# A four-layer graph network: loads in the order of first use, set-up behind the first products, new step orders, keys of graph 0 stacked from ScalarE's queue

## The chip, the cores and the metric

The kernel runs on one core of a Trainium2 chip. The metric is the device time in microseconds; each time given is the median of its runs. A core has five instruction streams, each in order: TensorE (PE, matrix products), VectorE (DVE), ScalarE (ACT), GpSimd (POOL) and SyncE (SP), which here only issues transfers. They meet in semaphores.

## What is computed

For 32 graphs of 256 nodes with 256 features and one shared adjacency, four layers, each with a residual and a norm:

```python
x = _layernorm(x + _L0_gnn_ref(x, adj, Wq, bq, Wk, bk, Wv, bv, Wo, bo))   # 8-head masked attention
x = _layernorm(x + _L1_gnn_ref(x, adj, W, b))                # deg * (x Wi + b) + adj (x Wj)
x = _layernorm(x + _L2_gnn_ref(x, adj, W, a_src, a_dst))     # one-head GAT
x = _layernorm(x + _L3_gnn_ref(x, adj, W_heads, ...))        # 4 GAT heads, a fifth over them, FFN, norm
```

## The kernel before

Each graph passes four streams of steps. **a** is attention: x (split xT into a high and a low fp32r part), q, k, v, eight heads of scores, normalise, turn (transposes), two mixes, out, norm. **b** is layers 1 and 2: x, z, near, norm1, f, scores, turn, mix, out, norm2. **c** is the four heads of layer 3: x, f, f1, four wh, then scores, normalise, turn, mix for each head, and join. **d** is the fifth head, the FFN and two norms. The product with each weight of layers 0, 1 and 3 is made of three fp32r products of high and low parts (lines 448 to 455).

A table written out by hand, TABLE (line 51), gives each step a place on PE, DVE, ACT, POOL and SP in this order. A place is delay x 100 + slot: in iteration i an engine does, in the order of the slots, each step for graph i - delay. The largest delay is 5, so five iterations fill the pipe and five empty it, written out, with a loop between (lines 339 to 351). An engine waits at a step until its semaphores are there, and all that follows on it waits too.

The scores need q and k stacked by head: `stack` (406) makes 12 transfers of 64 KB from SyncE for q and 12 for k, once `aq` and `ak` of DVE (978, 981) have made the low parts. ACT makes the high parts (`high`, 715). `a_scores` of PE (487) waits for q_stacked, k_stacked and v_set.

Set-up before: SP loads xT, x, then nine loads of stage a, six of b, thirteen of c (377 to 390). DVE waits for the nine, makes the mask `neg`, `deg`, the wide bias, then `attn_bias` and the low weights (875 to 889). PE turns the adjacency and makes the bias product (459 to 470) and waits for all of it before `aq`. ACT copies the turned adjacency and the high weights (693 to 698). POOL waits for `attn_bias` (1205). Behind v of graph 0 ACT makes the high parts of w1 and w3, POOL their low parts (1211); `fold_b` (902) follows `ak` on DVE; `fold_u3` (923) goes two reductions at a time behind the scores of graph 0, `fold_u5` (941) behind those of graph 1.

## Time and profile before

| | us |
|---|---|
| median of 3 runs | 1822.84 (1821.69 to 1826.25) |
| profiled execution, its own time | 1828.29 |
| its span, first to last instruction | 1826.5 |
| PE busy | 1691.4 (93%) |
| DVE busy | 1489.5 (82%) |
| ACT busy | 1220.4 (67%) |
| POOL busy | 933.4 (51%) |

Matmuls overlap in the records, each lasting longer than the step to the next, so PE's share says that it had work, not that it was at its peak. Busy time of a window is a union over an engine's instructions. Transfers are issued by a queue and land later; the landing ends the wait of whoever needs them.

### The profile page before, as it was taken

Reading aid. Unit: us, or ns where it says so; the run is one execution under the profiler, and the core shown is the slowest. Engines: PE = TensorE matmul, PEld = TensorE weight load, DVE = VectorE, ACT = ScalarE, POOL = GpSimd, SP = SyncE. Lnnn points to the kernel's source line nnn. Section 1 sums busy time; section 2 is a strip of 40 time slices with the busy share of each in tenths; the row PEclk is TensorE's granted clock in tenths of the full one; section 3 lists DMA queues with packets and bytes.
Section 4 is the critical chain, followed back from the end, with each engine's and each line's share of the span. In section 5 each row is a group of like instructions: output and inputs, shape, how many; then the busy total and the mean of one; then the engine's idle time right before and its main releaser. Section 6 shows DMA issues by size and latency. Waiting matters only on the chain.

```text
span 1826.5 us, 39142 instructions
## 1 busy us (share of the span) xinstructions
PE 1691.4 (93%) x11024; PEld 1476.7 (81%) x11024; DVE 1489.5 (82%) x5056; ACT 1220.4 (67%) x3372; POOL 933.4 (51%) x1647
## 2 busy tenths in 40 slices
PE   2667999999999999999999999999999999998875
PEld 2455888888888888888888889888888888876664
DVE  4435799888888898988888889898888888988763
ACT  2435687777777777777777777777777777854441
POOL 2233555556555555555655555655555555553321
PEclk8668999999999999999999999999999999999996
DMA  6111112221111212222111121222111111100000
GB/s 204 41 47 47 48 47 52 52 52 39 39 41 41 52 46 52 52 52 52 34 40 40 46 52 46 52 52 52 41 40 42 39 50 47 45 13 7 7 6 12
DMA packets 69736, 82.97 MB, mean 45 GB/s; under 512 B 14784, under 2 KB 44864, under 8 KB 69568
## 3 DMA queue, kind: packets, MB, share of 16 engines
q1 hardware_dynamic: 69696, 82.51, 17.6%
q8 instruction: 17, 0.28, 0.1%
q14 instruction: 23, 0.19, 0.0%
HBM read 23.73 MB, written 8.39 MB: 18 GB/s over the span
## 4 chain that ended last, share of the span: by engine, by line
PE 86%; DVE 7%; ACT 2%; issue 2%; SPq 2%; DMA 1%; POOL 0%; DVEq 0%; POOLq 0%; ACTq 0%
PE bk_cm L453 10%; PE bk_cm L532 9%; PE bk_d L444 8%; PE bk_at L437 7%; PE bk_d L633 6%; PE bk_b L444 6%; PE bk_cm L633 6%; PE bk_as L453 5%; PE bk_b L532 5%; PE bk_as L495 4%; PE bk_ao L513 3%; PE bk_ao L444 3%; PE bk_ct L437 3%; PE bk_at L453 3%; PE bk_b L437 1%
## 5 line engine op out<-in xcount | busy, mean ns | idle before, releaser
L1237 POOL TENSOR_SCALAR a_p<-a_p,a_inv 128x256 f32<-128x256 f32 x512 | 258.6, 519 | 293.4 <-DVE a_inv L1002 293.4
L736 ACT ACTIVATE a_p<-a_s,a_max 128x256 f32<-128x256 f32 x512 | 254.7, 502 | 34.0 <-DVE a_max L988 34.0
L988 DVE CUSTOM_DVE_ANT_0 a_s<-bk_as,neg 128x256 f32<-128x256 f32 x512 | 195.6, 419 | 93.7 <-PE bk_as L495 89.3
L1237 POOL TENSOR_SCALAR c_p<-c_p,c_inv 128x256 f32<-128x256 f32 x256 | 144.5, 577 | 243.4 <-DVE c_inv L1108 243.0
L708 ACT ACTIVATE a_pT<-bk_at 128x512 f32<-128x512 f32 x256 | 151.8, 593 | 65.2 <-PE bk_at L437 62.5
L495 PE MATMUL bk_as<-a_ks,a_qs 96*128 96x256 f32 x512 | 133.4, 344 | 47.0 <-DMA a_ks<-a_kl 30.2
L437 PE MATMUL bk_at<-ident,a_p 128*128 128x128 f32 x1024 | 165.0, 285 | 11.0 <-ACT a_pT L708 6.6
L453 PE MATMUL bk_cm<-c_pT_h,wh_h 128*128 128x256 f32 x512 | 159.5, 311 | 10.0 <-DVE c_hT L1117 8.2
L750 ACT ACTIVATE c_p<-c_s,c_nm 128x256 f32<-128x256 f32 x320 | 160.0, 506 | 12.9 <-DVE c_s L1056 7.7
L437 PEld LDWEIGHTS bk_at<-ident,a_p 128*128 128x128 f32 x1024 | 120.2, 144 | 43.2 <-issue 14.4
L1200 POOL TENSOR_TENSOR norm_ve<-norm_mv,eps 128x2 f32<-128x2 f32 x160 | 31.7, 198 | 228.9 <-DVE norm_mv L956 228.9
L453 PE MATMUL bk_cm<-c_pT_l,wh_h 128*128 128x256 f32 x512 | 145.0, 283 | 0.0
L453 PE MATMUL bk_cm<-c_pT_h,wh_l 128*128 128x256 f32 x512 | 145.0, 283 | 0.0
L495 PEld LDWEIGHTS bk_as<-a_ks,a_qs 96*128 96x128 f32 x512 | 92.1, 202 | 60.0 <-issue 33.2
L819 ACT ACTIVATE c_h<-bk_cm 128x258 f32<-128x258 f32 x32 | 12.4, 386 | 184.0 <-PE bk_cm L633 184.0
L1247 POOL TENSOR_SCALAR c_nf<-neg,c_f 128x256 f32<-128x256 f32 x256 | 124.7, 504 | 14.9 <-DVE c_f L1093 14.9
L633 PE MATMUL bk_d<-w,c_hT 128*128 128x258 f32 x512 | 119.5, 386 | 5.5 <-DVE c_hT L1117 5.5
L1202 POOL TENSOR_TENSOR norm_rstd<-norm_ve,minus_half 128x2 f32<-128x2 f32 x160 | 112.2, 702 | 12.5
L807 ACT ACTIVATE c_e<-bk_cm 128x512 f32<-128x512 f32 x128 | 75.2, 587 | 63.2 <-PE bk_cm L453 63.2
L633 PE MATMUL bk_cm<-w,c_hT 128*128 128x258 f32 x512 | 116.8, 380 | 0.0
L1056 DVE SCALAR_TENSOR_TENSOR c_s<-c_s 128x512 f32<-128x512 f32 x160 | 115.6, 722 | 0.0
L633 PEld LDWEIGHTS bk_d<-w,c_hT 128*128 128x128 f32 x512 | 96.2, 193 | 20.2 <-DVE c_hT L1117 7.0
(205 smaller groups left out, 5544.5 us busy)
## 6 DMA issues: line engine op xcount, KB each, us to landing
a_qs<-a_qh SPq DMA_DIRECT2D x256, 64.0 KB, 2.0
a_ks<-a_kh SPq DMA_DIRECT2D x256, 64.0 KB, 2.0
a_xT<-in_xT_dram SPq DMA_DIRECT2D x32, 256.0 KB, 2.9
a_x<-in_x_dram SPq DMA_DIRECT2D x32, 256.0 KB, 2.8
a_qs<-a_ql SPq DMA_DIRECT2D x128, 64.0 KB, 2.0
a_ks<-a_kl SPq DMA_DIRECT2D x128, 64.0 KB, 2.0
out_dram<-c_out SPq DMA_DIRECT2D x32, 256.0 KB, 2.2
c_hT<-in_a_dram SPq DMA_DIRECT2D x1, 1024.0 KB, 9.1
```

Of the source, the lines that this page charges most:

```text
L437: last = pe.transpose(dst[:, c, r * P:(r + 1) * P], src[:, r, c * P:(c + 1) * P], ident[:])
L444: last = pe.matmul(dst[:, m, :], lhsT[:, k, m * P:(m + 1) * P], rhs[:, k, :], start=(k == 0), stop=(k == chunks - 1))
L453: last = pe.matmul(dst[:, m, :], a[:, k, m * P:(m + 1) * P], b[:, k, :], start=(n == 0), stop=(n == 2 * len(pairs) - 1))
L495: last = pe.matmul(bk_as[:, m, :], a_qs[:, h % HG, h // HG, m * P:(m + 1) * P], a_ks[:, h % HG, h // HG, :], start=True, stop=True)
L532: last = pe.matmul(flat, a[:, k, m * P:(m + 1) * P], b[:, k, :, :].rearrange("p a b -> p (a b)"), start=(n == 0), stop=(n == 2 * len(pairs ...
L633: last = pe.matmul(flat, c_hT[:, k, m * P:(m + 1) * P], w5[:, k, :], start=(k == 0), stop=(k == HC - 1))
L708: act.activation(dst, src, ACT.Copy).then_inc(done.sem, 1)
L736: last = act.activation(a_p[:, h % 2, m, :], a_s[:, h % 2, m, :], ACT.Exp, bias=a_max[:, h % 2, m:m + 1], scale=-1.0, accum_out=a_sum[:, h ...
L750: last = act.activation(p[:, m, :], s[:, m, :], ACT.Exp, bias=nm[:, m:m + 1], scale=-1.0, accum_out=total[:, m:m + 1])
L988: last = dve.tensor_tensor_reduce(a_s[:, h % 2, m, :], bk_as[:, m, :], neg[:, m, :], -SCALE, HUGE, ALU.add, ALU.min, a_max[:, h % 2, m:m + 1])
L1237: last = pool.tensor_scalar(p[:, m, :], p[:, m, :], inv[:, m:m + 1], 1.0, ALU.mult, ALU.mult)
L1247: last = pool.tensor_scalar(nf[:, m, :], neg[:, m, :], f1(m), 1.0, ALU.add, ALU.mult)
```

## The change

Loads go out as xT, Wq with bq, Wk with bk, Wv, adjacency with wo, bv and bo, then x, then b's. Three new signals tell of the weights one by one. The loads of stage c leave this list.

PE starts with the q products, which wait for one low weight instead of three; `adj_turn` (adjacency and bias product, into other banks) follows v of graph 0. DVE starts with the low weights; `masks` and `fold_b` follow `ak`, and `attn_bias` is inside `fold_b`. ACT makes the high wq, xT's, then the high wk and wv. Behind v of graph 0 ACT issues the twelve key transfers of graph 0, then makes the high w1 and copies the adjacency; the high w3 follows `a_out`. POOL makes the low w1 behind a's x, the low w3 behind b's x. `fold_u3` goes with the scores of graph 1, `fold_u5` with those of graph 2. For graph 0 SP waits at its k step for the keys to land, and then issues c's loads.

Every order is new. In the new table SP does xT's next load, x's, q and k (before: q, k, x, xT). DVE does norm2 of b before join of c (before: after). On PE, the slots around the first scores are:

```
before: ... c mix 0 | d ffn2 | b turn | c turn 2 || a scores 0 | c mix 1 | a scores 1 | b mix | a scores 2 ...
after:  ... c mix 0 | d ffn2 | b turn | c turn 2 | a scores 0 || b mix | a scores 1 | c mix 1 | a scores 2 ...
before: ... c wh 2 | a k | d mix | c scores 2 | a mix 1 | c turn 0 | a v ...
after:  ... c scores 2 | c wh 2 | a k | a mix 1 | a v | c turn 0 ...
```

The table is cut to some of its lines; on each engine the work of an iteration is the same set of steps.

```diff
@@ -50,88 +50,88 @@
     "a": [
...
-        ("q", 0, 26, 3, 25, None, 0),
-        ("k", 0, 40, 13, 36, None, 1),
-        ("v", 0, 45, None, 41, None, None),
-        ("scores", 0, 100, 27, 101, None, None),
...
+        ("q", 0, 30, 11, 26, None, 2),
+        ("k", 0, 41, 21, 37, None, 3),
+        ("v", 0, 43, None, 41, None, None),
+        ("scores", 0, 55, 31, 100, None, None),
...
     "b": [
-        ("x", 0, 312, 243, 313, 218, None),
...
+        ("x", 0, 309, 246, 308, 221, None),
...
-        ("turn", 0, 354, 326, 351, None, None),
-        ("mix", 0, 403, None, 404, None, None),
...
-        ("norm2", 0, None, 352, None, None, None),
+        ("f", 0, None, 322, 340, 310, None),
+        ("scores", 0, 348, 326, 347, None, None),
+        ("turn", 0, 353, 330, 349, None, None),
+        ("mix", 0, 400, None, 401, None, None),
+        ("out", 0, 404, 341, None, 318, None),
+        ("norm2", 0, None, 356, None, None, None),
...
     "c": [
...
-        ("join", 0, 520, 451, 519, 502, None),
+        ("x", 0, 421, 401, 418, None, None),
...
+        ("join", 0, 518, 458, 519, 500, None),
...
@@ -282,6 +282,7 @@
+        wq_loaded, wk_loaded, wv_loaded = signal("wq_loaded"), signal("wk_loaded"), signal("wv_loaded")
...
@@ -374,20 +375,24 @@
-            loads_a = [(adj_i, rows(adj)), (w_raw[0], rows(Wq)), (bqc[:], bq),
-                       (w_raw[1], rows(Wk)), (bkc[:], bk), (w_raw[2], rows(Wv)),
-                       (wo[:], rows(Wo)), (bvc[:], bv), (bor, wide(bo))]
+            loads_a = [(adj_i, rows(adj)), (wo[:], rows(Wo)), (bvc[:], bv), (bor, wide(bo))]
...
-            sp.dma_start(a_xT[:], graph_rows(xT, 0)).then_inc(xT_loaded.sem, 16)
-            sp.dma_start(a_x[:], graph_rows(x, 0)).then_inc(x_loaded.sem, 16)
-            for sig, loads in ((a_loaded, loads_a), (b_loaded, loads_b), (c_loaded, loads_c)):
+            def load(sig, loads):
...
+            load(xT_loaded, [(a_xT[:], graph_rows(xT, 0))])
+            load(wq_loaded, [(w_raw[0], rows(Wq)), (bqc[:], bq)])
+            load(wk_loaded, [(w_raw[1], rows(Wk)), (bkc[:], bk)])
+            load(wv_loaded, [(w_raw[2], rows(Wv))])
+            load(a_loaded, loads_a)
+            load(x_loaded, [(a_x[:], graph_rows(x, 0))])
+            load(b_loaded, loads_b)
...
@@ -413,6 +418,16 @@
+            def stack_first(stack_keys):
+                def step(g, k):
+                    if not (isinstance(g, int) and g == 0):
+                        stack_keys(g, k)
+                    else:
+                        sp.wait_ge(k_stacked.sem, k_stacked.at(0))
+                        load(c_loaded, loads_c)
+                return step
...
@@ -420,12 +435,12 @@
-                ("a", "k"): stack(a_ks, (a_kh, a_kh, a_kl), kl_set, k_stacked),
+                ("a", "k"): stack_first(stack(a_ks, (a_kh, a_kh, a_kl), kl_set, k_stacked)),
...
-        LOADED = {"a": 9 * 16, "b": 6 * 16, "c": (H3 + 9) * 16}
+        LOADED = {"a": 4 * 16, "b": 6 * 16, "c": (H3 + 9) * 16}
...
@@ -457,18 +472,17 @@
-            pe.wait_ge(adjf_set.sem, 1)
-            turn(bk_at, adj_f).then_inc(adjT_in.sem, 1)
-            pe.wait_ge(bvw_set.sem, 1)
-            for k in range(DC):
-                last = pe.matmul(bk_as[:, 0, :], bv_wide[:, k, :], wo[:, k, :], start=(k == 0), stop=(k == DC - 1))
-            last.then_inc(ab_in.sem, 1)
-            pe.wait_ge(a_loaded.sem, LOADED["a"])
-            pe.wait_ge(adjT_set.sem, 1)
-            pe.wait_ge(ab_set.sem, 1)
-            pe.wait_ge(w_low_set.sem, 3)
...
+            def adj_turn():
+                pe.wait_ge(adjf_set.sem, 1)
+                turn(bk_b, adj_f).then_inc(adjT_in.sem, 1)
+                pe.wait_ge(bvw_set.sem, 1)
+                pe.wait_ge(a_loaded.sem, LOADED["a"])
+                for k in range(DC):
+                    last = pe.matmul(bk_cm[:, 0, :], bv_wide[:, k, :], wo[:, k, :], start=(k == 0), stop=(k == DC - 1))
+                last.then_inc(ab_in.sem, 1)
...
@@ -668,15 +682,20 @@
+            def av_first(g, k):
+                once(av, (w_low_set, 3))(g, k)
+                if isinstance(g, int) and g == 0:
+                    adj_turn()
...
-                ("a", "q"): aq, ("a", "k"): ak, ("a", "v"): av, ("a", "scores"): a_scores,
+                ("a", "q"): once(aq, (w_low_set, 1)), ("a", "k"): once(ak, (w_low_set, 2)), ("a", "v"): av_first, ("a", "scores"): a_scores,
...
-                ("b", "x"): once(bx_first, (b_loaded, LOADED["b"]), (u2_set, 1)), ("b", "z"): once(b_z, (w1_low_set, 1)), ("b", "near"): b_near_,
+                ("b", "x"): once(bx_first, (b_loaded, LOADED["b"]), (u2_set, 1), (adjT_set, 1)), ("b", "z"): once(b_z, (w1_low_set, 1)), ("b", "near"): b_near_,
...
@@ -690,12 +709,19 @@
-            act.wait_ge(adjT_in.sem, 1)
-            act.activation(adjT[:], bk_at[:], ACT.Copy).then_inc(adjT_set.sem, 1)
-            act.wait_ge(a_loaded.sem, LOADED["a"])
-            act.wait_ge(ident_set.sem, 1)
-            for w_h, w in zip((wq_h, wk_h, wv_h), w_raw):
-                act.activation(w_h[:], w, ACT.Copy).then_inc(w_high_set.sem, 1)
+            act.wait_ge(wq_loaded.sem, 2 * 16)
+            act.activation(wq_h[:], w_raw[0], ACT.Copy).then_inc(w_high_set.sem, 1)
+            def wkv_high():
+                act.wait_ge(wk_loaded.sem, 2 * 16)
+                act.activation(wk_h[:], w_raw[1], ACT.Copy).then_inc(w_high_set.sem, 1)
+                act.wait_ge(wv_loaded.sem, 16)
+                act.activation(wv_h[:], w_raw[2], ACT.Copy).then_inc(w_high_set.sem, 1)
+            def adjT_copy():
+                act.wait_ge(ident_set.sem, 1)
+                act.wait_ge(adjT_in.sem, 1)
+                act.activation(adjT[:], bk_b[:], ACT.Copy).then_inc(adjT_set.sem, 1)
...
@@ -845,6 +871,14 @@
+            def stack_first_keys():
+                act.wait_ge(kl_set.sem, kl_set.at(0))
+                for r, part in enumerate((a_kh, a_kh, a_kl)):
+                    for j in range(HG):
+                        act.dma_start(a_ks[r * DH:(r + 1) * DH, j, :, :].bitcast(F32),
+                                      part[j * DH:(j + 1) * DH, :, :].bitcast(F32)).then_inc(k_stacked.sem, 16)
...
@@ -855,8 +889,8 @@
-                ("a", "x"): ax, ("a", "q"): aq, ("a", "k"): ak, ("a", "v"): after(av, w1_high, w3_high),
-                ("a", "scores"): a_scores, ("a", "turn"): a_turn, ("a", "out"): a_out,
+                ("a", "x"): after(ax, wkv_high), ("a", "q"): aq, ("a", "k"): ak, ("a", "v"): after(av, stack_first_keys, w1_high, adjT_copy),
+                ("a", "scores"): a_scores, ("a", "turn"): a_turn, ("a", "out"): after(a_out, w3_high),
...
@@ -872,23 +906,23 @@
-            dve.wait_ge(a_loaded.sem, LOADED["a"])
-            dve.tensor_copy(adj_f[:], adj_i).then_inc(adjf_set.sem, 1)
-            dve.wait_ge(adjf_set.sem, 1)
-            dve.tensor_scalar(neg[:], adj_f[:], 0.0, MASKED, ALU.is_equal, ALU.mult).then_inc(neg_set.sem, 1)
-            dve.tensor_reduce(deg[:], adj_f[:], AX_X, ALU.add).then_inc(neg_set.sem, 1)
-            dve.wait_ge(consts_set.sem, 2)
-            for k in range(DC):
-                last = dve.tensor_scalar(bv_wide[:, k, :], ones[:], bvc[:, k:k + 1], None, ALU.mult)
-            last.then_inc(bvw_set.sem, 1)
-            dve.wait_ge(ab_in.sem, 1)
-            dve.tensor_tensor(attn_bias[:], bk_as[:, 0, :], bor, ALU.add).then_inc(ab_set.sem, 1)
...
-            dve.wait_ge(neg_set.sem, 2)
-            dve.wait_ge(ident_set.sem, 1)
+            def masks():
+                dve.wait_ge(a_loaded.sem, LOADED["a"])
+                dve.tensor_copy(adj_f[:], adj_i).then_inc(adjf_set.sem, 1)
+                dve.wait_ge(consts_set.sem, 2)
+                for k in range(DC):
+                    last = dve.tensor_scalar(bv_wide[:, k, :], ones[:], bvc[:, k:k + 1], None, ALU.mult)
+                last.then_inc(bvw_set.sem, 1)
+                dve.wait_ge(adjf_set.sem, 1)
+                dve.tensor_scalar(neg[:], adj_f[:], 0.0, MASKED, ALU.is_equal, ALU.mult).then_inc(neg_set.sem, 1)
+                dve.tensor_reduce(deg[:], adj_f[:], AX_X, ALU.add).then_inc(neg_set.sem, 1)
+                dve.wait_ge(neg_set.sem, 2)
+                dve.wait_ge(ident_set.sem, 1)
...
@@ -913,6 +947,8 @@
+                dve.wait_ge(ab_in.sem, 1)
+                dve.tensor_tensor(attn_bias[:], bk_cm[:, 0, :], bor, ALU.add).then_inc(ab_set.sem, 1)
...
@@ -992,9 +1028,9 @@
-                if isinstance(g, int) and g == 0:
+                if isinstance(g, int) and g == 1:
...
-                if isinstance(g, int) and g == 1:
+                if isinstance(g, int) and g == 2:
...
@@ -1202,31 +1238,34 @@
-            pool.wait_ge(ab_set.sem, 1)
...
-            def w_low():
-                pool.wait_ge(w1_high_set.sem, 1)
-                for t in range(2):
-                    last = pool.tensor_tensor(w1_l[:, :, t, :], w1_raw[t], w1_h[:, :, t, :].bitcast(F32), ALU.subtract)
-                last.then_inc(w1_low_set.sem, 1)
-                pool.wait_ge(w3_high_set.sem, 1)
-                for h in range(H3):
-                    last = pool.tensor_tensor(w3_l[:, :, h, :], w3_raw[h], w3_h[:, :, h, :].bitcast(F32), ALU.subtract)
-                last.then_inc(w3_low_set.sem, 1)
...
-                    w_low()
+                    pool.wait_ge(w1_high_set.sem, 1)
+                    for t in range(2):
+                        last = pool.tensor_tensor(w1_l[:, :, t, :], w1_raw[t], w1_h[:, :, t, :].bitcast(F32), ALU.subtract)
+                    last.then_inc(w1_low_set.sem, 1)
+            def bx_first(g, k):
+                if isinstance(g, int) and g == 0:
+                    pool.wait_ge(db_set.sem, 1)
+                bx(g, k)
+                if isinstance(g, int) and g == 0:
+                    pool.wait_ge(w3_high_set.sem, 1)
+                    for h in range(H3):
+                        last = pool.tensor_tensor(w3_l[:, :, h, :], w3_raw[h], w3_h[:, :, h, :].bitcast(F32), ALU.subtract)
+                    last.then_inc(w3_low_set.sem, 1)
...
+                if isinstance(g, int) and g == 0:
+                    pool.wait_ge(ab_set.sem, 1)
...
```

## Rows read from the trace of the kernel before

**Rows 1.** The page, part 1: busy us, share of span, instructions.

```profile
PE 1691.4 (93%) x11024; PEld 1476.7 (81%) x11024; DVE 1489.5 (82%) x5056; ACT 1220.4 (67%) x3372; POOL 933.4 (51%) x1647
```

**Rows 2.** Windows: busy us of PE, PEld, DVE, ACT, POOL; PEclk, DMA, GB/s.

```profile
0.00:39.80 39.80, 9.18 (x44) 7.56 (x45) 17.09 (x33) 9.46 (x17) 9.97 (x16) 0.85 0.76 228
39.80:79.00 39.20, 21.62 (x116) 15.84 (x117) 17.20 (x79) 15.51 (x46) 9.39 (x17) 0.67 0.20 48
...
122.30:161.20 38.90, 26.33 (x164) 21.36 (x164) 18.97 (x78) 19.82 (x58) 13.83 (x25) 0.81 0.22 55
...
256.40:1581.00 1324.60, 1324.60 (x8948) 1175.44 (x8946) 1179.56 (x4031) 981.33 (x2732) 752.19 (x1326) 1.00 0.18 46
...
1680.70:1728.50 47.80, 39.49 (x220) 32.89 (x220) 36.25 (x105) 23.21 (x59) 17.55 (x31) 1.00 0.02 6
```

**Rows 3.** Chain of waits, first 42 us: start us, us, what.

```profile
5.81 4.86 DMA c_pT<-in_bo_dram
...
15.24 1.65 POOL a_xT_l L1209
...
18.33 2.92 PE bk_as L453 x12
...
37.72 1.99 DMA a_ks<-a_kl
```

**Rows 4.** DMA issues: count, KB each, median us to landing.

```profile
c_e<-in_WqT_dram SPq DMA_DIRECT2D x1, 256.0 KB, 3.7
```

**Rows 5.** Timeline, first 75 us: start us, us, what, idle before.

```profile
23.16 2.49 SPq L412 DMA_DIRECT2D a_qs<-a_qh  x4
...
23.58 0.88 DVE L974 SCALAR_TENSOR_TENSOR a_kl<-bk_at,bkc,a_kh 128x256 fp32r<-128x256 f32 x2 [0.44 <-ACT a_kh L718]
...
24.98 0.60 ACT L708 ACTIVATE a_v<-bk_as 128x512 f32<-128x512 f32 x1 [1.43 <-PE bk_as L453]
```

**Rows 6.** Views of lines 412, 911, 882: ns min/median/max, first, last start.

```profile
L412 SPq DMA_DIRECT2D a_ks<-a_kh x256: 507/591/663, 30.8 to 1573.9; - x128
...
L911 DVE TENSOR_SCALAR row_of<-ones,ident x4: 1298/1332/1400, 26.6 to 30.5; 128x128 fp32r<-128x128 f32 x4
...
L882 DVE TENSOR_SCALAR c_o<-ones,bvc x2: 275/276/278, 12.1 to 12.3; 128x128 f32<-128x128 f32 x2
```

**Rows 7.** Timeline of POOL, from 29 us and from 131 us.

```profile
29.20 2.48 POOL L1219 TENSOR_TENSOR w_l<-c_s,w_h 128x512 fp32r<-128x512 f32 x2
...
131.44 1.85 POOL L1237 TENSOR_SCALAR a_p<-a_p,a_inv 128x256 f32<-128x256 f32 x4
```

**Rows 8.** Timeline of PE from 1019 us; then PE and ACT at 1045.

```profile
1019.81 0.60 PE L437 MATMUL bk_b<-ident,b_p 128*128 128x128 f32 x4
...
1020.61 0.48 PE L495 MATMUL bk_as<-a_ks,a_qs 96*128 96x256 f32 x2
...
1020.93 0.37 PE L453 MATMUL bk_cm<-c_pT_h,wh_h 128*128 128x256 f32 x1
...
1044.84 0.60 PE L437 MATMUL bk_cs<-ident,x 128*128 128x128 f32 x4
...
1045.53 0.60 ACT L708 ACTIVATE x3T_h<-bk_cs 128x512 fp32r<-128x512 f32 x1 [0.88 <-PE bk_cs L437]
```

**Rows 9.** Timeline of PE from 1056 us, then SyncE's queue.

```profile
1056.74 0.28 PE L453 MATMUL bk_at<-a_xT_h,wk_h 128*128 128x256 f32 x1
...
1058.18 1.89 PE L444 MATMUL bk_d<-c_h,c_pT 128*128 128x256 f32 x8
...
1065.15 2.49 SPq L412 DMA_DIRECT2D a_ks<-a_kl  x4
```

**Rows 10.** Timeline in the drain, behind a join.

```profile
1701.36 0.43 DVE L1122 COPY c_h<-bk_d 128x258 f32<-128x258 f32 x1 [1.70 <-PE bk_cm L633]
1701.71 0.94 DVE L965 TENSOR_SCALAR x<-b_t,norm_mv,norm_rstd 128x256 f32<-128x256 f32 x2
...
1702.70 0.66 PE L437 MATMUL bk_cs<-ident,x 128*128 128x128 f32 x4 [1.38 <-DVE x L965]
```

More of the change, by code:

```diff
@@ new lines @@
+        ("normalise", 5, None, 100, None, 102, None),
+        ("turn", 4, 124, None, 124, None, None),
+        ("mix", 0, 120, None, None, 116, 201),
+        ("scores", 7, 123, 102, 127, None, None),
+        ("normalise", 6, None, 108, None, 104, None),
+        ("turn", 5, 131, None, 128, None, None),
+        ("normalise", 7, None, 112, None, 106, None),
+        ("turn", 6, 136, None, 131, None, None),
+        ("turn", 7, 138, None, 134, None, None),
+        ("mix", 1, 142, None, None, None, None),
@@ L85 @@
+        ("out", 0, 211, 154, 146, 205, None),
+        ("norm", 0, None, 237, None, None, None),
     ],
     "b": [
-        ("x", 0, 312, 243, 313, 218, None),
-        ("z", 0, 317, 255, 320, None, None),
-        ("z", 1, 331, 305, 328, None, None),
-        ("near", 0, 335, 309, None, 308, None),
-        ("norm1", 0, None, 312, None, None, None),
-        ("x2", 0, None, None, None, None, None),
-        ("f", 0, None, 316, 342, 311, None),
-        ("scores", 0, 348, 321, 348, None, None),
@@ new lines @@
+        ("scores", 3, 450, 428, 450, None, None),
+        ("normalise", 2, None, 427, None, 412, None),
+        ("turn", 1, 449, 429, 445, None, None),
+        ("mix", 0, 451, 432, 448, None, None),
+        ("normalise", 3, None, 435, None, 413, None),
+        ("turn", 2, 454, 436, 451, None, None),
+        ("mix", 1, 502, 439, 502, None, None),
+        ("turn", 3, 505, 443, 504, None, None),
+        ("mix", 2, 507, 444, 507, None, None),
+        ("mix", 3, 512, 450, 512, None, None),
@@ L135 @@
+        ("turn", 0, 533, 510, 529, None, None),
+        ("mix", 0, 537, 517, 533, None, None),
+        ("x", 0, 545, None, 539, 511, None),
+        ("ffn1", 0, 547, None, 544, None, None),
+        ("ffn2", 0, 552, 548, None, 520, None),
+        ("norm3", 0, None, 553, None, 523, None),
+        ("norm4", 0, None, 555, None, None, 504),
     ],
@@ L1174, in _ @@
             run(dve, DVE, {
[L1175 removed]
+                ("a", "q"): aq, ("a", "k"): after(ak, masks, fold_b), ("a", "scores"): a_scores_first, ("a", "normalise"): a_normalise,
                 ("a", "out"): a_out, ("a", "norm"): a_norm,
```

96 lines of the change are left out of this document (34 added, 62 removed).

## Prediction

> **What bounds the kernel now.** I read the windows first, cut where the scores of each new graph begin [rows 2]. Three regimes show. From 256.4 to 1581 us, 26 graphs pass at 1324.6 / 26 = 50.95 us each with TensorE busy for all of it and VectorE for 89%: TensorE sets this stretch alone, and it is 73% of the span; the page's share says the same of the whole [rows 1]. Ahead of it lies the fill: 39.8 us before the first scores, then steps of about 39 to 44 us in which TensorE is busy about half of the time. Behind it lies the drain, steps of about 48 us (47.8 in the one shown) with a busy TensorE for 39.5 us, and a tail. Fill and drain are bounded by chains across engines, so time saved there is saved whole, while in the middle only a stall can be added.
>
> The chain of waits through the first 40 us comes next [rows 3]. The first instruction of VectorE waits for bo, the ninth load of the group, to 10.67 us. Mask, bias product, six weight parts and the low half of xT follow, and the q products start at 18.33 us. The queue of SyncE is then the chain: 24 stacking transfers, one about every 0.63 us, each issue 0.59 us [rows 6], from 23.16 us [rows 5] to the last landing at 39.7 us, where the scores start at 39.81.
>
> **Start.** After the change the q products wait for xT, Wq and bq, for one copy of each and for xT's low part. Loads are issued about 0.5 us apart, so Wq goes out at 1.3 us, bq at 1.8. With 3.7 us to landing [rows 4], and as much for bq, they are in by about 5.5. Two ScalarE copies (start to start about 0.55 us) end at 6.6, GpSimd's low part of 1.65 us [rows 3] at 8.3, and TensorE starts at 8.3 where it started at 18.3. The twelve q products take 2.92 us [rows 3]. From the first q product to the first q transfer took 23.16 - 18.33 = 4.83 us, so that queue starts at 13.1. The k and v products ran at the fast pitch before (1.6 us for twelve). Starting cold they may take 2.9 each, and I take this: k to 14.1, v to 17.0, its copy (0.60 us, [rows 5]) to 17.7. The low part of k (0.88, [rows 5]) is done by 16, so the twelve key transfers on ScalarE's queue begin after the copy, at 17.7. No transfer was issued by ScalarE before; the nearest price is SyncE's 0.59 each [rows 6]. Eleven steps of 0.63 and 1.99 us of landing give 26.7 for the first scores, **13 us earlier**. Fast products would give 15, an issue at twice the price 6. Below the 0.59, the q transfers (13.1 + 6.9 + 2.0 = 22.0) are the floor, 17 us. Range of the term: -6 to -17.
>
> What was ahead now has to hide between 16 and 27.7, when VectorE gets the first scores. Adjacency turn and bias product follow v on TensorE (1.1 and 2.1 us), done by about 21. On VectorE the mask takes 2 us, and the folds and selectors took 10.4, which would end at 28.3. But 5.1 of it are four selector writes at 1.33 us each, made while GpSimd wrote low weights; two instructions of the same kind and size took 0.276 each with GpSimd idle [rows 6], and in the new order GpSimd is idle there. So VectorE is free by about 24, cost nothing; without that cover it costs 0.6. The Trainium skill ("SBUF — State Buffer", Who interferes with whom) says that a VectorE instruction in a two-port mode and one of GpSimd lock each other out for the whole instruction; by it the selectors are short again, as I take. ScalarE's w1 and adjacency copies come behind its transfers and end about 2 us ahead of need. The 13 loads of stage c took 11.7 us of SyncE's queue. They move behind the first scores, where SyncE's next business, the q stack of graph 1, is 21 us away, and the load of graph 1's xT is moved ahead of them: nothing.
>
> **Fill.** The fold of u3 (two reductions per head) moves from graph 0 to 1, that of u5 from 1 to 2. Followed through the first step, where turns, exponentials and the copies between them bind anyway, the step shortens from 39.2 by only 0.6 us. Graph 2's step gains the eight pairs, some 6.5 us of VectorE in a step where VectorE is busy for 19 of 38.9 [rows 2], a part of it on the score loop: +1 to +3. The low parts of w3 (two pairs of 2.48 us, [rows 7]) now stand on GpSimd between two normalisations of graph 2, with a residual of 1.27 ahead of them. The pair at 131.44 [rows 7] is torn apart, and the fifth ends near 138.3, ahead of the turn at 140.6 that reads it: hidden, but by about 2 us only; as much is lost per further us if not. High parts of w3 (2.3 us of ScalarE) move behind graph 0's output copy, under the key transfers. I take **+2 us** for all of this and the new orders, -2 to +5.
>
> **Steady stretch.** The same steps make a period, with fifteen changes between fp32 and fp32r in either order, so nothing can be gained; I look for new tight spots. In the old order a softmax turn of stage b at 1019.81 had its product with x2 only after two mix and score steps. In the new one the c turn and one score product stand between, and the product is due where 1020.93 stands [rows 8], 1.12 us after the turn starts. It needs the copy of ScalarE: turn to copy 0.69 us (1044.84 to 1045.53), copy 0.60 [rows 8], and about 0.05 to release, 1.34. That is 0.2 us of stall, 26 times: **+5.7 us**. Zero if the wait falls into the turn ahead of it instead, and with a second such spot 11. The other is the keys: k products start at 1056.74, their last transfer is issued at 1065.15 + 3 x 0.63 = 1067.04 and lands 2.0 us later, at 1069.0; the next scores come at 1020.61 [rows 8] + 50.95 = 1071.56, a slack of 2.5 us. The new order takes the d product and one score (1.9 us, from 1058.18 [rows 9] to 1060.1) out from between. Slack 0.6, no stall taken.
>
> **Drain.** There VectorE's copy of h2 stood ahead of norm2, so that the turn of x3 (1702.70) came 1.36 us after the last join product (ends 1701.34): the wait and 0.94 us of norm [rows 10]. The new order has norm2 ahead of the copy, and the turn follows the join at once: 1.3 us in each of four steps, **-5 us**. In these steps c's masks and b's norm chain also change places; 0 to -8. The tail of stage d is as before.
>
> **Sum.** -13 + 2 + 5.7 - 5 = -10.3 us. The profiled execution took 1828.3 us (span 1826.5) and becomes 1818; the median of the runs, 5.5 us below it, goes from 1822.84 to **1812.5**.
>
> **Rivals.** (A) The new steady order has no stall: 50.95 stays, 5.7 us less, 1807. For it: TensorE had no wait in 26 periods in spite of several gaps of 0.1 us in the old order; against: the 1.34 us above. (B) The two queues hinder each other while both issue. The profile can't show it, as ScalarE issued nothing. One after the other, 24 issues from 13.1 us on end at 28.3 and land at 30.3: the first scores come 3.6 us later than I forecast, 1816. The Trainium skill ("Perfetto Trace Analysis", DMA Instruction — HWDGE) says that the block which generates descriptors is shared by two sequencers and locked for exclusive use; by that rule this is what happens. (C) Slower: the keys come too late in every period. Their slack is 0.6 us; ScalarE's high part of k has a weight copy and an exponential (1.1 us) ahead of it, VectorE's low part a norm. From a stall of 0.6 us per period on, 26 x 0.6 = 16 us, the gain of start and drain (16 less 2 and the other stalls) is gone; with 1 us it is 1812.5 - 5.7 + 26 = 1833. For it: little slack; against: half of the period's VectorE work can shift. (D) It does not do what it says: the first scores come early, but the fill steps with their new orders (a normalisation now ahead of the next score on VectorE) and the unchanged drain give it back, 1822.
>
> **Chances.** Forecast 0.43, A 0.22, B 0.10, C 0.11, D 0.14. The forecast's own bounds run from 1804 to 1820. With A at one end, and D and part of C at the other, the range is 1800 to 1826. About 0.3% (5.5 us) is what a measurement can tell from no change, so faster means under 1817.4: 0.39 + 0.22 + 0.08 + 0.02 = 0.71; the same 0.18; slower, over 1828.3, 0.11.
>
> **What would show it.** First q product near 8 us, first key transfer near 18, first scores near 27; key issues on ScalarE at 0.59 us (B: over 1 us, or gaps, while SyncE issues). The distance of scores between graphs in the steady stretch at 51.15, with a wait of TensorE before b's product for ScalarE's copy (A: 50.95; C: waits for the key transfers). Turn of x3 directly behind the join in the drain, steps of about 46.5. Fill steps of 38.6, about 43 and 40. Most of all the period would make it wrong: each 0.1 us of it is 2.6 us.

## The result, and the profile after

The changed kernel takes **1814.48 us** (median of 5 runs, 1812.12 to 1816.07) where the kernel before took 1824.05 beside it: a ratio of 0.9947, interval 0.9934 to 0.9959. In a second set of runs it was 0.9934 (0.9921 to 0.9947). Forecast were 1812.5 us and a range of 1800 to 1826. The profiled execution took 1813.8 us, its span is 1812.0.

First the windows of the changed kernel, cut as in [rows 2] (columns: stretch, length, busy PE, PEld, DVE, ACT, POOL, granted clock, DMA share, GB/s).

```profile
0.00:23.50 23.50, 7.72 (x44) 6.95 (x45) 10.80 (x33) 7.33 (x13) 2.40 (x11) 0.95 0.76 212
23.50:63.00 39.50, 24.17 (x117) 17.93 (x117) 9.21 (x44) 18.40 (x52) 10.95 (x19) 0.59 0.52 157
63.00:104.10 41.10, 23.87 (x125) 18.16 (x125) 18.20 (x84) 16.13 (x47) 10.79 (x20) 0.67 0.21 52
104.10:149.00 44.90, 26.98 (x165) 21.24 (x165) 28.65 (x110) 20.09 (x58) 19.54 (x29) 0.80 0.19 47
...
247.90:1574.20 1326.30, 1326.14 (x8948) 1177.31 (x8945) 1162.11 (x4030) 970.69 (x2731) 791.78 (x1326) 1.00 0.18 46
1574.20:1812.00 237.80, 194.15 (x1054) 162.24 (x1052) 162.97 (x493) 112.03 (x289) 89.61 (x155) 0.92 0.03 9
```

Measured between the first scores of graph 0, graph 5 and graph 31, before and after:

| part | before | after | difference | forecast |
|---|---|---|---|---|
| start, to graph 0's scores | 39.8 | 23.5 | -16.3 | -13 |
| fill, graphs 0 to 5 | 216.6 | 224.4 | +7.8 | +2 |
| steady, 26 periods | 1324.6 | 1326.3 | +1.7 | +5.7 |
| drain and tail | 245.5 | 237.8 | -7.7 | -5 |
| sum | | | -14.5 | -10.3 |

The medians differ by 9.6 us and the spans by 14.5: the profiled execution of the kernel before lay 4.2 us above its median of 1824.05, this one 0.7 us below its own.

**Start.** The chain of waits through the first 24 us of the changed kernel (start us, us, what), cut to the pieces that matter:

```profile
1.80 3.22 DMA bqc<-in_bq_dram
5.58 0.62 ACT a_xT_h L734
6.27 1.28 POOL a_xT_l L1243
7.68 2.91 PE bk_as L468 x12
10.62 0.85 ACT a_qh L744 x2
11.50 0.89 DVE a_ql L1010 x2
12.40 0.61 SPq L417
...
23.50 0.78 PE bk_as L509 x2
```

The loads are no longer in it beyond bq. The steps have the lengths that rows of before gave, but for GpSimd's low part (1.28 us, where [rows 3] has 1.65). The chain runs over SyncE's queries, whose last transfer lands at 21.85 us. The keys, issued by ScalarE, land later still. Here are the two queues at work beside each other, from the timelines of ACT and of SyncE:

```profile
14.29 0.60 ACT L734 ACTIVATE a_v<-bk_as 128x512 f32<-128x512 f32 x1 [1.20 <-PE bk_as L468]
14.31 5.10 ACTq L879 DMA_DIRECT2D a_ks<-a_kh  x8
19.44 2.55 ACTq L879 DMA_DIRECT2D a_ks<-a_kl  x4
```

```profile
12.40 2.51 SPq L417 DMA_DIRECT2D a_qs<-a_qh  x4
14.96 2.83 SPq L417 DMA_DIRECT2D a_qs<-a_ql  x4
17.82 2.53 SPq L417 DMA_DIRECT2D a_qs<-a_qh  x4
```

ScalarE's first key transfer is issued at 14.3 us, not at 17.7, each 0.64 us behind the one before (5.10 / 8). SyncE's second four take 2.83 us where four take 2.49 alone: 0.3 us is what the overlap costs there. The last key is issued at 21.4 us and lands at 23.4, and the scores start at 23.50.

**Fill.** In graph 2's step (104.1 to 149.0) VectorE is busy for 28.65 us, 9.7 more than in [rows 2]. The fold of u5 is 16 instructions there, those of line 934; on GpSimd the low parts of w3 (line 1261) stand beside some of them. Timelines of VectorE and GpSimd:

```profile
112.28 1.37 DVE L934 CUSTOM_DVE_ANT_0 c_pT<-w,c_p 128x256 f32<-128x256 f32 x1
113.69 0.42 DVE L934 CUSTOM_DVE_ANT_0 c_pT<-w,c_p 128x256 f32<-128x256 f32 x1
...
117.01 1.19 DVE L934 CUSTOM_DVE_ANT_0 c_pT<-w,c_p 128x256 f32<-128x256 f32 x1
118.24 1.37 DVE L934 CUSTOM_DVE_ANT_0 c_pT<-w,c_p 128x256 f32<-128x256 f32 x1
...
121.06 1.36 DVE L934 CUSTOM_DVE_ANT_0 c_pT<-w,c_p 128x256 f32<-128x256 f32 x1
```

```profile
112.09 1.27 POOL L1271 TENSOR_TENSOR a_res<-a_x,attn_bias 128x512 f32<-128x512 f32 x1
...
116.61 1.30 POOL L1310 TENSOR_TENSOR b_res<-x,deg_bias 128x512 f32<-128x512 f32 x1
117.86 2.87 POOL L1261 TENSOR_TENSOR w_l<-c_s,w_h 128x512 fp32r<-128x512 f32 x2
120.70 2.85 POOL L1261 TENSOR_TENSOR w_l<-c_p,w_h 128x512 fp32r<-128x512 f32 x2
123.53 0.93 POOL L1276 TENSOR_SCALAR a_p<-a_p,a_inv 128x256 f32<-128x256 f32 x2
```

The same instruction takes 0.42 us alone and up to 1.37 beside a two-input instruction of GpSimd, and each long one ends some 0.3 us behind one of GpSimd's (113.65 and 113.36); GpSimd's pair takes 2.87 where it took 2.48 in [rows 7]. Each engine delays the other. VectorE's side is on the chain of waits: what stands behind the long reductions in VectorE's order comes late, and TensorE waits for it twice (the usual wait for `a_max` is 1.05 us):

```profile
120.36 0.50 PE L509 MATMUL bk_as<-a_ks,a_qs 96*128 96x256 f32 x2 [1.75 <-DVE a_max L1024]
123.14 1.61 PE L527 MATMUL bk_ao<-a_pT,a_v 128*32 128x256 f32 x16 [2.28 <-DVE a_res L1043]
```

**Steady.** The product that was to wait, in TensorE's timeline of the changed kernel:

```profile
1012.04 0.60 PE L452 MATMUL bk_b<-ident,b_p 128*128 128x128 f32 x4
1012.65 0.66 PE L452 MATMUL bk_ct<-ident,c_p 128*128 128x128 f32 x4
1013.07 0.48 PE L509 MATMUL bk_as<-a_ks,a_qs 96*128 96x256 f32 x2
1013.38 1.95 PE L459 MATMUL bk_b<-b_res,x 128*128 128x256 f32 x8
```

It starts 1.34 us behind the turn, as worked out, and right behind the scores ahead of it, so it does not wait itself. What stands between takes 1.34 us, not the 1.12 that [rows 8] gave, because TensorE pauses once more, ahead of c's turn: that turn starts 0.61 us behind b's, where it was 0.44 in the kernel before. The products (PE) have no row in the waits view of the steady stretch, but the weight loads ahead of them (PEld) have one that the kernel before does not have (us in total, times, longest us):

```profile
PEld bk_ct L452 <- DVE c_pT_l L1148: 6.1, 25, 0.2
```

VectorE still reads the bank `bk_ct` into which this turn writes: the read ends at 1012.60 us, and TensorE goes on at 1012.65. So a stall of 0.2 us a period is there, at another place than the one named.

**Drain.** Joins and turn of x3 in the changed kernel, as in [rows 10]:

```profile
1686.30 3.65 PE L647 MATMUL bk_cm<-w,c_hT 128*128 128x258 f32 x16
1689.79 0.64 PE L452 MATMUL bk_cs<-ident,x 128*128 128x128 f32 x4
```

The 1.38 us of idle ahead of the turn are gone. In the kernel before they stood ahead of three turns of x3, at 1653, 1703 and 1752 us; ahead of the one at 1605, TensorE had other work and was not idle.

### The profile page after: what moved, and what is told of

It is laid out like the page before. It is cut to its first block, busy times and chain, and to the rows that moved or that the text cites. A ratio compares the mean times of both kernels' runs of the same rounds, so it can differ in the third digit from the quotient of the medians.

```text
span 1812.0 us, 39168 instructions
## 1 busy us (share of the span) xinstructions
PE 1694.4 (94%) x11024; PEld 1481.9 (82%) x11024; DVE 1464.8 (81%) x5056; ACT 1210.1 (67%) x3372; POOL 976.8 (54%) x1647
## 4 chain that ended last, share of the span: by engine, by line
PE 88%; DVE 6%; ACT 2%; issue 2%; SPq 1%; POOL 1%; DMA 1%; DVEq 0%; POOLq 0%; ACTq 0%
PE bk_cm L468 10%; PE bk_cm L546 9%; PE bk_d L459 9%; PE bk_b L459 6%; PE bk_at L452 6%; PE bk_d L647 6%; PE bk_cm L647 6%; PE bk_as L468 5%; PE bk_b L546 5%; PE bk_as L509 4%; PE bk_ct L452 3%; PE bk_ao L527 3%; PE bk_ao L459 3%; PE bk_at L468 3%; PE bk_d L452 2%
## 5 line engine op out<-in xcount | busy, mean ns | idle before, releaser
L1276 POOL TENSOR_SCALAR a_p<-a_p,a_inv 128x256 f32<-128x256 f32 x512 | 283.8, 566 | 177.8 <-DVE a_inv L1038 177.7
L762 ACT ACTIVATE a_p<-a_s,a_max 128x256 f32<-128x256 f32 x512 | 255.6, 503 | 31.9 <-DVE a_max L1024 23.5
L1276 POOL TENSOR_SCALAR c_p<-c_p,c_inv 128x256 f32<-128x256 f32 x256 | 132.1, 527 | 247.1 <-DVE c_inv L1144 247.1
L452 PE MATMUL bk_at<-ident,a_p 128*128 128x128 f32 x1024 | 159.5, 279 | 14.8 <-ACT a_pT L734 9.6
L1286 POOL TENSOR_SCALAR c_nf<-neg,c_f 128x256 f32<-128x256 f32 x256 | 137.6, 551 | 58.3 <-DVE c_f L1129 58.3
L734 ACT ACTIVATE x3T_h<-bk_cs 128x512 fp32r<-128x512 f32 x32 | 19.2, 599 | 222.7 <-PE bk_cs L452 222.7
L468 PE MATMUL bk_cm<-c_pT_h,wh_h 128*128 128x256 f32 x512 | 152.5, 298 | 7.2 <-DVE c_hT L1153 7.2
L509 PE MATMUL bk_as<-a_ks,a_qs 96*128 96x256 f32 x512 | 124.8, 327 | 35.9 <-DMA a_ks<-a_kl 13.5
L734 ACT ACTIVATE c_pT_h<-bk_ct 128x512 fp32r<-128x512 f32 x128 | 76.1, 595 | 75.9 <-PE bk_ct L452 73.3
L1087 DVE CUSTOM_DVE_ANT_0 c_s<-bk_cs,c_nf 128x256 f32<-128x256 f32 x256 | 96.8, 414 | 24.7 <-POOL c_nf L1286 23.9
```

The source lines that it names most:

```text
L452: last = pe.transpose(dst[:, c, r * P:(r + 1) * P], src[:, r, c * P:(c + 1) * P], ident[:])
L468: last = pe.matmul(dst[:, m, :], a[:, k, m * P:(m + 1) * P], b[:, k, :], start=(n == 0), stop=(n == 2 * len(pairs) - 1))
L509: last = pe.matmul(bk_as[:, m, :], a_qs[:, h % HG, h // HG, m * P:(m + 1) * P], a_ks[:, h % HG, h // HG, :], start=True, stop=True)
L734: act.activation(dst, src, ACT.Copy).then_inc(done.sem, 1)
L762: last = act.activation(a_p[:, h % 2, m, :], a_s[:, h % 2, m, :], ACT.Exp, bias=a_max[:, h % 2, m:m + 1], scale=-1.0, accum_out=a_sum[:, h ...
L1276: last = pool.tensor_scalar(p[:, m, :], p[:, m, :], inv[:, m:m + 1], 1.0, ALU.mult, ALU.mult)
```

## Experiments

All are timed against the kernel before. First scores, fill (sum of five steps), period and drain (from graph 31's first scores to the end) are of each profiled execution, in us. The four kernels marked * ran on another chip, where the kernel before took 1821.59 us; the others ran beside 1824.05 to 1824.47. So kernels are compared by their ratios, which are estimated from all runs and need not be the quotient of two medians.

| kernel | median | ratio (interval) | first | fill | period | drain |
|---|---|---|---|---|---|---|
| before | 1824.05 | | 39.8 | 216.6 | 50.95 | 245.5 |
| changed | 1814.48 | 0.9947 (0.9934 to 0.9959) | 23.5 | 224.4 | 51.01 | 237.8 |
| changed, again | 1812.32 | 0.9934 (0.9921 to 0.9947) | 24.5 | 226.0 | 51.01 | 237.8 |
| new set-up, old orders | 1825.64 | 1.0009 (1.0000 to 1.0017) | 23.6 | 233.4 | 50.93 | 242.8 |
| the same, new SyncE column * | 1813.16 | 0.9946 (0.9928 to 0.9965) | 23.1 | 222.4 | 50.90 | 242.6 |
| old set-up, new orders | 1826.15 | 1.0013 (1.0004 to 1.0022) | 39.9 | 220.6 | 51.00 | 235.6 |
| keys on SyncE | 1820.16 | 0.9971 (0.9957 to 0.9984) | 28.5 | 226.4 | 51.01 | 233.1 |
| w3 low parts later * | 1808.55 | 0.9926 (0.9907 to 0.9945) | 24.2 | 221.3 | 51.00 | 232.3 |
| u5 later * | 1808.79 | 0.9921 (0.9904 to 0.9937) | 24.3 | 223.3 | 51.00 | 234.1 |
| both later | 1810.07 | 0.9916 (0.9903 to 0.9929) | 23.2 | 225.5 | 51.02 | 237.8 |
| join copy ahead of norm2 * | 1832.12 | 1.0051 (1.0033 to 1.0069) | 24.0 | 227.8 | 51.56 | 237.3 |
| b turn one place earlier | 1838.65 | 1.0076 (1.0063 to 1.0089) | 23.5 | 226.3 | 51.90 | 238.4 |
| that and w3 later | 1836.48 | 1.0062 (1.0049 to 1.0075) | 24.3 | 221.9 | 51.90 | 235.3 |
| old orders, join behind norm2, w3 later | 1822.69 | 0.9998 (0.9988 to 1.0008) | 24.4 | 216.9 | 51.45 | 238.1 |

**Set-up and orders apart.** The new set-up with the old TABLE:

> The changed kernel with the table of orders of the kernel before; the set-up behind the first products, the order of the loads and the key transfers on ScalarE's queue stay. Theory 1 (the start's gain is of the set-up and the transfers, the drain's is of the orders): first scores of graph 0 within 1 us of 23.5 us, steady period 50.95 us, distance from graph 30's first scores to the end of the span back from 237.8 to about 245.5; the fill from graph 0's to graph 5's first scores tells how much of the 7.8 us given back there is of the orders: all of it if 216.6 comes again, none if 224 stays. With half of it: 1824 - 16.3 + 4 = 1812 median. Rival (the start was won by the new orders of the first queries and keys, which stand one slot apart in the new table): first scores later than 26 us.

The first scores come at 23.6 us and nothing is won: graph 0's step takes 50.2 us, not 39.2. The chain names the cause.

```profile
32.04 0.94 SPq L387
33.02 6.48 DMA a_xT<-in_xT_dram
```

ScalarE's timeline shows who stood behind it:

```profile
39.61 0.63 ACT L734 ACTIVATE a_xT_h<-a_xT 128x512 fp32r<-128x512 f32 x1 [13.14 <-DMA a_xT<-in_xT_dram]
40.14 0.49 ACT L762 ACTIVATE a_p<-a_s,a_max 128x256 f32<-128x256 f32 x1
```

The old order has the load of graph 1's xT behind the keys in SyncE's program, and now the thirteen stage c loads stand there. The exponentials of graph 0 queue behind a copy for graph 1. The next run gives SyncE the order of the new table, which has the loads of xT and of x ahead of the stacks:

```diff
-        ("x", 0, None, None, 3, 0, 3),
-        ("q", 0, 26, 3, 25, None, 0),
-        ("k", 0, 40, 13, 36, None, 1),
+        ("x", 0, None, None, 3, 0, 0),
+        ("q", 0, 26, 3, 25, None, 2),
+        ("k", 0, 40, 13, 36, None, 3),
...
-        ("mix", 0, 122, None, None, 117, 202),
+        ("mix", 0, 122, None, None, 117, 201),
```

> The new set-up with the old table of orders (1825.6 us, no gain), and of the new table only the places in SyncE's column of stage a: the load of graph 1's transposed input stands ahead of the first query stack, not behind the first key stack. In the run without this that load was issued at 33.0 us, behind the thirteen loads of stage c, and landed at 39.5, and ScalarE waited from 31 to 39.6 us for it, so that graph 0's step took 50.2 us and not 39.2. Theory 1 (this one queue place is what kept the start's gain from the end): graph 0's step 39.2 us again, everything behind it 11 us earlier; median 1825.6 - 11 = 1814.6. Rival (something else of the old orders holds graph 0's step, its w1 or adjacency copies on ScalarE behind the key transfers): step over 45 us, median over 1820.

Graph 0's step is 39.4 us again. By the ratios (0.9946 for 1.0009) this kernel is 11.5 us faster than the one without, and level with the changed kernel. So the set-up and SyncE's new order give all that the change gives; the other new places together give nothing that can be measured. The orders alone bring nothing in the old set-up either:

> The kernel before with nothing but the new table of orders. Theory 1: first scores stay near 39.8 us, the drain is 237.8 us (as in the changed kernel), the period 51.0; the fill lies near 216.6 if the orders cost nothing there, and near 224 if they do. Median 1824 - 7.7 + 1.7 = 1818 in the first case and 1826 in the second. Rival: the drain's 7.7 us need something of the new set-up too; then the drain stays at 245 and the kernel is at 1824 or above.

The drain is 9.9 us shorter (7.2 against the old orders at a clock of 1.00), the fill 4.0 longer (graph 3's step 46.6 for 43.5), the periods 1.5 longer together, and the median is no better than before. So the drain's gain needs nothing of the new set-up.

**Two queues.** Graph 0's keys on SyncE's queue again (ScalarE's twelve transfers are left out, too; the cut shows SyncE's part):

```diff
-                    if not (isinstance(g, int) and g == 0):
-                        stack_keys(g, k)
-                    else:
-                        sp.wait_ge(k_stacked.sem, k_stacked.at(0))
+                    stack_keys(g, k)
+                    if isinstance(g, int) and g == 0:
                         load(c_loaded, loads_c)
```

> The changed kernel, but graph 0's twelve key transfers stand on SyncE's queue again, behind the twelve of the queries, as before; the loads of stage c are issued behind them. Theory 1 (the two queues issue side by side): 24 issues one behind the other from 12.4 us, the last one about 24 x 0.63 = 15.1 us on, at 27.5, and 2 us to land: first scores at 29.5 us, 6.0 later than with two queues; median 1814.5 + 6 = 1820.5. Rival (the blocks behind the two queues take turns, so that two queues save nothing, or one queue alone issues faster than 0.63): first scores within 1 us of 23.5, median 1814.5. Second rival: the 6 us are absorbed in the fill (chains there wait for something else, the weights of stage b and c among them); first scores at 29.5 but the end moves by under 3 us.

From 11.87 us on SyncE issues 24, the last four like this:

```profile
24.54 2.49 SPq L417 DMA_DIRECT2D a_ks<-a_kl  x4
```

The scores start at 28.54 us, 5.0 later, where 6.0 were forecast; half a microsecond of the miss is the queue's earlier start. So the second queue is worth about what the sum of issues says, in the start. At the end it is less clear. The median is 5.7 us above that of the changed kernel (by the ratios 4.4, and 6.7 against its second set), but the seven executions fall in two groups, 1813.6 to 1816.0 and 1820.2 to 1821.9. The profiled one is of the first group and only 2.2 us above that of the changed kernel: its fill is 2.0 us longer, its drain 4.7 us shorter, with the same orders. What the drain does is told in the last section.

**The collision in graph 2's step.** GpSimd's four low parts of w3 behind the mask of b:

```diff
             def bx_first(g, k):
...
                 bx(g, k)
-                if isinstance(g, int) and g == 0:
-                    pool.wait_ge(w3_high_set.sem, 1)
...
             def bf(g, _):
...
                 add_mask(b_nf, lambda m: b_f[:, m, 0:1], bnf_set)
+                if isinstance(g, int) and g == 0:
+                    pool.wait_ge(w3_high_set.sem, 1)
...
```

> The changed kernel with the four low parts of w3 on GpSimd behind the mask of stage b of graph 0, not behind the input of stage b. With both moves (1810.1 us) graph 2's step went from 44.9 to 40.9 us and graph 3's from 46.3 to 49.7. Theory 1 (GpSimd's low parts between two normalisations of graph 2 are the cost): graph 2's step about 41, graph 3's 46 to 47, median 1810 to 1811. Rival (the collision with the fold of u5 is the cost, and either move cures it, but the fold costs where it stands): graph 2's step 42 to 43 here, median 1812 to 1813.

VectorE's fold of u5 with graph 3's scores:

```diff
-                if isinstance(g, int) and g == 2:
+                if isinstance(g, int) and g == 3:
                     fold_u5(h)
```

> The changed kernel with the fold of u5 with the scores of graph 3, not of graph 2; GpSimd's low parts of w3 stay. Theory 1 (GpSimd's low parts are the cost): graph 2's step stays at 43 or above, graph 3's goes from 46.3 to 49, median 1816 to 1818, slower than the changed kernel. Rival (the fold's long pairs are the cost): graph 2's step about 41, graph 3's 49, median 1812 to 1814.

And both:

> The changed kernel with two pieces of set-up moved: GpSimd's four low parts of w3 stand behind the mask of stage b of graph 0 instead of behind stage b's input, and VectorE's fold of u5 stands with the scores of graph 3 instead of graph 2. In the changed kernel both lie in graph 2's step: GpSimd is held from 116.6 to 123.6 us and VectorE's pairs of the fold take 1.2 us meanwhile instead of 0.35. Theory 1 (the two collide on graph 2's step and cost it about 5 us): the distance between first scores of graph 2 and 3 falls from 44.9 to about 40, graph 3's grows by 1 to 3, fill 224.4 to 220 to 222, median 1811.5. Rival (graph 2's step is long because of the new orders): the distance stays at 44 or above, and graph 3's grows by the fold: 1815 to 1817.

Either move alone takes graph 2's step from 44.9 to 41.8 and 41.6 us. With the fold away GpSimd's four are short again, here in the run with u5 later:

```profile
L1261 POOL TENSOR_TENSOR w_l<-c_s,w_h x2: 1270/1279/1288, 120.1 to 121.3; 128x512 fp32r<-128x512 f32 x2
L1261 POOL TENSOR_TENSOR w_l<-c_p,w_h x2: 1277/1287/1297, 122.6 to 123.8; 128x512 fp32r<-128x512 f32 x2
```

Both moved away give 40.9 us, hardly less, so about 3 of the 4 us are the two beside each other, and not either's own length: of the theories, the one of the collision stands, which either move cures. The 40.9 us are also what graph 2's step takes with the new orders and the old set-up (41.0); the kernel before had 38.9. Later the fold still costs graph 3's step (48.2 us for 46.3; 49.7 with both moved), so the three fills are 221.3, 223.3 and 225.5 us for 224.4. By the ratios the three are 1.5 to 5.7 us faster than the changed kernel, but their intervals overlap that of its second set, so which of the four is the fastest stays open.

**The steady order.** VectorE's join copy moved ahead of norm2:

```diff
-        ("z", 0, 315, 257, 317, None, None),
+        ("z", 0, 315, 258, 317, None, None),
...
-        ("norm2", 0, None, 356, None, None, None),
+        ("norm2", 0, None, 357, None, None, None),
...
-        ("join", 0, 518, 458, 519, 500, None),
+        ("join", 0, 518, 456, 519, 500, None),
```

> The changed kernel with VectorE's copy of the joined heads ahead of norm2 of the graph behind, as before the change; nothing else moved. Theory 1 (this place is worth 1.3 us in each of four drain steps, and nothing in the steady stretch): distance from graph 31's first scores to the end 237.8 + 5 = 243, period 51.01, median 1814.5 + 5 = 1819.5. Rival (the drain's gain is of other places of the new orders, or the clock): distance within 1.5 us of 237.8, median within 2 us of 1814.5.

The copy passes two steps, norm2 and z of stage b, so this is not norm2's place alone. Both theories missed where the cost lies: the periods grew by 0.55 us (14 us in all), with a wait for z's low part that the changed kernel doesn't have:

```profile
PE bk_b L546 <- DVE b_z_l L1060: 5.3, 25, 0.2
```

The drain as a whole took 237.3 us for 237.8, as the rival had it; but it tells the place's price only where the clock is alike. The first whole step of it, here and in the run with w3 later:

```profile
1661.40:1707.90 46.50, 39.40 (x222) 33.12 (x222) 36.34 (x106) 23.07 (x58) 19.30 (x33) 1.00 0.02 6
```

```profile
1640.20:1685.30 45.10, 39.15 (x221) 33.08 (x220) 36.25 (x107) 23.07 (x58) 19.36 (x33) 1.00 0.02 7
```

From one turn of x3 to the next it is 46.44 us for 45.12: 1.3 us, as forecast. With the old orders it is 47.8 us, at a clock of 1.00 too; the other 1.4 are of places that no run took apart.

Stage b's turn ahead of d's second feed-forward product:

```diff
-        ("turn", 0, 353, 330, 349, None, None),
+        ("turn", 0, 352, 330, 349, None, None),
...
-        ("ffn2", 0, 552, 548, None, 520, None),
+        ("ffn2", 0, 553, 548, None, 520, None),
```

> The changed kernel with TensorE's turn of stage b's softmax one place earlier, ahead of stage d's second feed-forward product. The prediction had the product with x2 wait 0.2 us in every period; the trace has it exactly 1.34 us behind the turn, and a period of 51.01 us where the old orders have 50.90 to 50.94. Theory 1 (the place of the turn costs 0.06 to 0.1 us of the period): period 50.90 to 50.95, median 1.5 to 3 us below the changed kernel's. Rival (the 0.1 us are of other places, or the turn now waits for its input itself): period 51.0 or above, median the same or later.

```profile
PE bk_b L452 <- ACT b_p L776: 23.5, 25, 0.9
```

The turn now waits 0.9 us for the exponential in every period: the second theory, at a far higher price. Together with w3 later:

> The changed kernel with GpSimd's low parts of w3 later (1808.6 us in its own run) and stage b's turn one place earlier. Theory 1: the two add up, 1806 to 1807 us. Rival (the turn's place brings nothing): 1808.5.

Period 51.90 again. Last, the best of both tables, as it seemed: old orders, new SyncE column, w3 later, and

```diff
-        ("join", 0, 520, 451, 519, 502, None),
+        ("join", 0, 520, 454, 519, 502, None),
```

> The new set-up with the old orders but for three things: SyncE's column of stage a from the new table (with that alone 1813.2 us), GpSimd's low parts of w3 behind the mask of stage b, and VectorE's copy of the joined heads behind norm2 of the graph behind. Theory 1 (norm2 ahead of the copy is worth 1.3 us in each of four drain steps, and z of stage b, which stays where it was in the old orders, keeps the period at 50.9): distance from graph 31's first scores to the end 242.6 - 5 = 237.5, graph 2's step 41 in place of 44.2, period 50.90, median 1813.2 - 5 - 3 = 1805. Rival (the copy in its new place makes stage d or the heads of the next graph wait in every period, as the changed kernel did where the copy was moved back): period over 51.1, median over 1810.

Fill (216.9) and drain (238.1) became what was hoped, but each period 0.55 us longer, 14 us in all, with the wait below. The copy stands three places later here, behind norm2, a normalisation and a score. The drain's gain is not 1.3 us a step, either: the idle ahead of the turn of x3 is gone, and yet the first whole step of the drain took 47.4 us where the old orders have 47.8, at a clock of 1.00 in both. So what norm2's place brings depends on what stands around it.

```profile
PE bk_d L564 <- ACT c_diag L791: 6.2, 25, 0.3
```

**The changed kernel again.**

> The changed kernel once more, beside the runs of this call. Theory 1 (its executions differ by TensorE's granted clock in the drain and in graph 5's step, which was 0.89 to 0.97 there in its first profile and up to 1.00 in others with the same orders): median within 3 us of 1814.5; in the new profile the steady period is 51.0 again, and drain or fill differ from 237.8 and 224.4 by more than 1 us where the clock differs, and nowhere else. Rival (the differences between executions come from the loads at the start): the first scores move by 2 us or more and the rest stays.

Both theories are half right: the steady period and the drain came out the same, and so did the clock there (0.96, 0.89 and 0.91 in its steps); the first scores moved by 1.0 us, and graph 1's step by 1.7, with a clock of 0.62 for 0.67.

## Why the prediction was right, and where it was not

**Start**: the mechanism holds, and -13 was a term mis-sized by 3.3 us. The first q product (8.3 forecast, 7.68 measured) and SyncE's first transfer (13.1, 12.40) fit. Mis-sized was ScalarE's first. "Starting cold they may take 2.9 each" was said of the k and v products: q took 2.9, but k 1.8 and v 1.7. TensorE ran q at a pitch of 0.21 us and went over to 0.12 within k, at 10.8 us, so the copy of v and the first key transfer came at 14.3, not at 17.7. (The profile gives a granted clock of 1.00 on both sides of that point, so it does not name the reason.) The prediction had this case as a bound: fast products, 15 us. From there to the scores it was 9.2 us, where 9.0 were forecast.

**Rival B** (the queues hinder each other) fell: 24 issues end at 21.99 us, 9.6 behind the first, where one queue took 15.2. What remains of it is 0.3 us on SyncE's side. The Trainium skill ("Perfetto Trace Analysis", DMA Instruction — HWDGE) says that the block which generates descriptors is locked for exclusive use. A lock over the whole 0.6 us of an issue would have made the issues take turns, and the trace doesn't bear that out. Whether the two slowest of SyncE's issues there (0.69 and 0.78 us) are a shorter lock is not shown.

**"Nothing" for the moved loads** was right for the order of the change and too short as a reason. The cover was the new place of the load of graph 1's xT, which the prediction named without a price; without it 11 us are lost, two thirds of the start's gain.

**Selectors**: four of 0.336 us, about as taken (0.276 from a like instruction; 1.33 in [rows 6]), with GpSimd idle.

**Fill** failed: +2 was taken, +7.8 measured, outside the bounds of -2 to +5. Graph 2's step is 6.0 us longer, graph 3's 2.9. With the old orders the set-up costs 5.3 us in graph 2's step (44.21 for 38.92). The new orders without the set-up cost the fill 4.0 us: 2.1 in graph 2's step, 3.2 in graph 3's and 0.9 in graph 4's, with 2.2 gained ahead of them. Two steps of the prediction failed. The new orders were taken into the +2 without a row or a term of their own. And of the set-up, "hidden, but by about 2 us only" for w3's low parts and "+1 to +3" for the fold did not hold: both were costed with the lengths they have alone, though [rows 6] had shown selectors of 1.33 us beside GpSimd's low parts. The row was used where it favoured the change and not where it spoke against it. The Trainium skill ("SBUF — State Buffer", Who interferes with whom) says that a VectorE instruction with two SBUF inputs contends with a GpSimd instruction that reads SBUF; the 0.42 and 1.37 us agree.

**Steady** failed: +5.7 was forecast, +1.7 measured. The 1.34 us of need were exact, the 1.12 of time there were not. In the new order TensorE waits 0.2 us ahead of c's turn for VectorE's read of that turn's bank, which the prediction did not look at, and behind this pause the product with x2 has what it needs. The pause comes to 6.1 us in 25 periods, and yet the period grew by only 0.06 us (50.95 to 51.01). So the rest of the new order must give back about 0.1 us of it; where, I can't say. Rival A (no stall) was right in the time, but a stall there is. Of rival C, the slack of the keys was forecast well: 0.6 us, where the trace has 0.84 from the last landing to the scores. The danger was real though not its place: three moves of a step by one to three places each cost 0.55 to 0.9 us in every period, 14 to 23 us.

**Drain**: -5 forecast, -7.7 measured. 1.3 us for the place of norm2, and of z with it, is what the run shows in the first whole step; other places bring 1.4 more there. "In each of four steps" was wrong: the idle stood ahead of three turns, so that this place is worth some 4 us (an estimate: 3 x 1.3). The clock moves the total on both sides: the kernel before had 0.97 in its first two whole steps, and with the same orders and 1.00 there the drain took 242.8 us, not 245.5; what the changed kernel loses is told below.

Against the profiled execution one term missed by +5.8 us and three by -3.3, -4.0 and -2.7. They come to -4.2 us together. The medians differ by 9.6 us where 10.3 were forecast, because the profiled execution of the kernel before, to which the terms are compared here, was 4.2 us slow and that of the changed one 0.7 fast. So the close number is in part cancelling and in part luck.

## What to carry to other kernels

Where a start is shortened, look at what was queued behind its old length: one load behind thirteen others cost 11 of the 16 us won, where its place was left as it was. Cost work that is moved beside another engine's by its length beside that engine, not alone. In a stretch where one engine is full, an order without a new wait is worth more than the gain of any place tried here: moving one step by one to three places cost 14 to 23 us, and the whole change gave 10.
